# A decoder layer with mixture of experts: routing made inside the attention before it, and expert weights loaded into dead attention buffers

**Profiler page.** One profiled execution on the slowest core, in us unless ns is written; L12 is line 12 of the kernel. 1 busy time (PEld: TensorE's weight loads), 2 busy tenths in 40 slices (PEclk: granted clock), 3 DMA queues, 4 the chain that ended last, 5 costly groups with the idle time before them and its releaser, 6 DMA issues. The chain is left out here.

```text
span 1698.2 us, 30262 instructions
## 1 busy us (share of the span) xinstructions
PE 1468.4 (86%) x9810; PEld 1021.3 (60%) x9811; DVE 968.1 (57%) x2224; ACT 795.4 (47%) x1601; POOL 625.1 (37%) x668
## 2 busy tenths in 40 slices
PE   3899999999869999589999999983436999999994
PEld 2455565555458888455555555543434888788873
DVE  2677767777447776377777777746661222332321
ACT  1366555556624444146665565652323444444441
POOL 3354445433211110355554554324661222222221
PEclk9799999999979999789999999995557999999997
DMA  7432333323020000233233332304662233323324
GB/s 137 146 102 83 95 95 96 96 84 92 16 71 14 25 13 1 95 105 99 93 102 111 100 110 85 116 16 139 191 185 53 49 50 50 50 50 50 50 44 123
DMA packets 165137, 139.21 MB, mean 82 GB/s; under 512 B 46624, under 2 KB 158624, under 8 KB 164896
## 3 DMA queue, kind: packets, MB, share of 16 engines
q1 hardware_dynamic: 142528, 116.56, 23.2%
q0 software_dynamic: 13296, 17.77, 5.7%
q10 hardware_dynamic: 9200, 3.41, 1.1%
HBM read 88.69 MB, written 53.16 MB: 84 GB/s over the span
## 5 line engine op out<-in xcount | busy, mean ns | idle before, releaser
L651 DVE TENSOR_REDUCE self_maxes<-self_row 128x1 f32<-128x384 f32 (+3 forms) x352 | 213.2, 637 | 97.2 <-PE self_row L389 94.8
L651 DVE TENSOR_REDUCE ffn_maxes<-ffn_row 128x1 f32<-128x384 f32 (+3 forms) x352 | 213.4, 637 | 91.2 <-PE ffn_row L389 88.4
L538 ACT ACTIVATE self_probs<-self_key 128x512 f32<-128x512 f32 (+1 forms) x352 | 186.3, 558 | 101.0 <-PE self_key L401 97.5
L538 ACT ACTIVATE ffn_probs<-ffn_key 128x512 f32<-128x512 f32 (+1 forms) x352 | 186.1, 558 | 98.0 <-PE ffn_key L401 94.3
L1550 POOL DMA_INDIRECT result_rows<-x_sb,expert_meta x71 | 110.6, 1558 | 291.8 <-DVE x_sb L1646 256.5
L386 PE MATMUL self_row<-k_rows,self_q_rows 96*128 96x384 bf16 (+3 forms) x512 | 133.2, 313 | 20.7 <-DVE self_maxes L651 11.5
L386 PE MATMUL ffn_row<-k_rows,ffn_q_rows 96*128 96x384 bf16 (+3 forms) x512 | 132.6, 312 | 19.5 <-DVE ffn_maxes L651 12.2
L717 POOL TENSOR_SCALAR_AFFINE_SELECT self_probs<-self_probs 128x512 f32<-128x512 f32 x128 | 80.6, 636 | 164.8 <-ACT self_probs L538 164.8
L1613 ACT ACTIVATE x_sb<-expert_ht 128x512 f32<-128x512 f32 x71 | 42.5, 598 | 204.0 <-PE expert_ht L1576 204.0
L1602 PE MATMUL expert_out<-y_sb,x_sb 128*128 x568 | 134.1, 379 | 0.8 <-ACT x_sb L1613 0.8
L717 POOL TENSOR_SCALAR_AFFINE_SELECT ffn_probs<-ffn_probs 128x512 f32<-128x512 f32 x128 | 80.5, 637 | 144.3 <-ACT ffn_probs L538 144.3
(11 more groups left out here) (322 smaller groups left out, 3517.2 us busy)
## 6 DMA issues: line engine op xcount, KB each, us to landing
self_q_rows<-self_parts SPq DMA_DIRECT2D x192, 64.0 KB, 2.3
k_rows<-self_parts SPq DMA_DIRECT2D x192, 64.0 KB, 2.3
ffn_q_rows<-ffn_parts SPq DMA_DIRECT2D x192, 64.0 KB, 2.4
k_rows<-ffn_parts SPq DMA_DIRECT2D x192, 64.0 KB, 2.3
x_sb<-sorted_rows SPq DMA_DIRECT2D x71, 128.0 KB, 2.2
x_sb<-in_L_ffn_w_dram SPq DMA_DIRECT2D x32, 256.0 KB, 2.9
self_parts<-self_parts_q SPq DMA_DIRECT2D x16, 384.0 KB, 2.7
self_parts<-self_parts_k SPq DMA_DIRECT2D x16, 384.0 KB, 2.6
```

What stands on the lines that cost most here:

```text
L538: act.activation(probs[g % 2][:, at:at + len(heads) * n], key_ps[(u + g) % 2][:, 0:len(heads) * n], ACT.Exp, scale=DK ** -0.5).then_inc(ex ...
L651: dve.tensor_reduce(maxes[g % 2][:, heads[0]:heads[-1] + 1, qt], row_ps[step % ROW_BANKS][:, 0:len(heads) * n].rearrange("p (h n) -> p h n ...
```

**Starting point.**

| | before |
|---|---|
| median of 3 runs | 1701.02 us (1700.13 to 1706.64) |
| profiled execution, its own time | 1699.92 us |
| its span in the trace | 1698.2 us |
| TensorE matmul busy | 1468.4 us (86%) |
| VectorE busy | 968.1 us (57%) |
| ScalarE busy | 795.4 us (47%) |
| GpSimd busy | 625.1 us (37%) |

**Reference program.**

```python
x = x + self_attention(layernorm(x))                 # 16 heads of 16
x = x + cross_attention(layernorm(x), ctx, ctx)
h = layernorm(x, ln1_scale, ln1_shift)
y = x + attention(h, wq, wk, wv, wo, bo)             # 16 heads, causal
h = layernorm(y, ln2_scale, ln2_shift)
scores = h @ gate_w                                  # 4096 tokens x 8 experts
topk_scores, topk_idx = top_k(scores, 2)
topk_probs = softmax(topk_scores)
weight = sum(one_hot(topk_idx, 8) * topk_probs[..., None], axis=1)
e = silu(h @ w1[e]) * (h @ w2[e])                    # 256 -> 512, for each expert
out = sum_e(weight[:, e] * (e @ w3[e]))              # 512 -> 256
x = x + (y + out)
```

**Change tried.** The routing stage is gone. Its jobs are hooks of the second attention, two sequences behind the sequence whose scores are made; the pipeline gets one more body (TAIL) in which only the routing of the last sequence runs. Normalisation of the rows goes from VectorE to ScalarE, in place. A row carries its place and eight weights, zero for the experts that were not chosen, so both copies of a token are the same row; the experts stage picks the column by the tile's expert. The split of w1 and w2 is made in the cross attention, by ScalarE and GpSimd, four pieces in each sequence's body, and goes to DRAM; ScalarE's queue loads it back, 2 MB for each expert, into the place of attention buffers, when these are no longer read. w3 goes into the place of x. Buffers get fixed addresses for that.

```diff
 PLACE, WEIGHT = D, D + 1
-ROW = D + 2
+ROW = D + 1 + E_N
...
+PRO, FIRST, MID, LAST, DRAIN, TAIL = -1, 0, 1, NSEQ - 1, NSEQ, NSEQ + 1
...
+    (0, 0): [("rs0", -2, None)],
+    (0, 1): [("rs1", -2, None)],
+    (0, 2): [("rs2", -2, None)],
+    (0, 3): [("root", -2, None)],
+    (0, 5): [("out", -2, None)],
+    (0, 7): [("nm0", -2, None)],
+    (0, 8): [("nm1", -2, None)],
+    (0, 10): [("rt0", -2, 0)],
+    (1, 0): [("rt1", -2, 1)],
+    (1, 1): [("gt0", -2, 0)],
+    (1, 2): [("logits", -2, None)],
+    (1, 3): [("top", -2, None)],
+    (1, 4): [("top_at", -2, None)],
+    (1, 5): [("expert_of", -2, None)],
+    (1, 6): [("one_hot", -2, None), ("ratio", -2, None), ("w3", -2, None)],
+    (1, 7): [("chosen", -2, None)],
+    (1, 10): [("denom", -2, None)],
+    (2, 0): [("first", -2, None)],
+    (2, 1): [("second", -2, None)],
+    (2, 2): [("scaled", -2, None)],
+    (2, 3): [("dense", -2, None)],
+    (2, 4): [("cn0", -2, 0)],
+    (2, 5): [("base", -2, None)],
+    (2, 6): [("picked", -2, None)],
+    (2, 7): [("row_f", -2, None)],
+    (2, 8): [("row_of", -2, None)],
+    (2, 9): [("put0", -2, None)],
+    (3, 0): [("put1", -2, None)],
+    (3, 1): [("put2", -2, None)],
+    (3, 2): [("put3", -2, None)],
+    (3, 4): [("put4", -2, None)],
+    (3, 5): [("put5", -2, None)],
+    (3, 6): [("put6", -2, None)],
+    (3, 8): [("put7", -2, None)],
+}
+FFN_HOOKS = {at: ROUTE_HOOKS.get(at, []) + ATT_HOOKS.get(at, []) for at in sorted({*ATT_HOOKS, *ROUTE_HOOKS})}
+FFN_LAST = NSEQ + 1
...
-                                if job[:2] == "mt":
+                                if job == "out":
+                                    sp.wait_ge(stream_done, (b + 1) * 2)
+                                    sp.dma_start(out_dram[b * SEQ:(b + 1) * SEQ, :].rearrange("(t p) d -> p t d", p=P),
+                                                 x_sb[:, tiles(b), :]).then_inc(stream_out, 16)
+                                elif job == "w3":
+                                    sp.wait_ge(stream_out, (b + 1) * 16)
+                                    sp.dma_start(x_sb[:, tiles(b), :], w["w3"][b].rearrange("(c p) n -> p c n", p=P)).then_inc(expert_in, 16)
...
-                                if job[:2] == "ut":
+                                if job[:2] == "rt":
+                                    pe.wait_ge(rows_normed, (b + 1) * 2)
+                                    transposes(out, [rows_of(b)[:, t, k * P:(k + 1) * P] for t in range(TT)], full)
+                                elif job == "gt0":
+                                    pe.wait_ge(misc_free[1], turns.before(c, "rt1") + 1)
+                                    for t in range(TT):
+                                        for kc in range(KC):
+                                            mm = pe.matmul(out[:, t * E_N:(t + 1) * E_N], route_ht(kc)[:, t * P:(t + 1) * P], gate[:, kc, :],
+                                                           start=(kc == 0), stop=(kc == KC - 1), skip_group_check=True)
+                                    mm.then_inc(full, 1)
+                                elif job == "cn0":
+                                    pe.wait_ge(made, 3)
+                                    pe.wait_ge(route_steps, reached(b, "chosen"))
+                                    flat = chosen[:].rearrange("p t e -> p (t e)")
+                                    pe.matmul(out[:, 0:TT * E_N], before_bf[:], flat, start=True, stop=False, skip_group_check=True)
+                                    for t in range(TT):
+                                        for at in range(t + 1, TT + 1):
+                                            mm = pe.matmul(out[:, at * E_N:(at + 1) * E_N], ones_bf[:], chosen[:, t, :], start=False,
+                                                           stop=(t == TT - 1), skip_group_check=True)
+                                    mm.then_inc(full, 1)
+                                elif job[:2] == "ut":
...
-                                if bank is None or job[:2] in ("ut", "wo"):
+                                if job in ("nm0", "nm1"):
+                                    act.wait_ge(root_done, (b + 1) * 2)
+                                    for t in (0, 1) if job == "nm0" else (2, 3):
+                                        row = rows_of(b)[:, t, 0:D]
+                                        ins = act.activation(row, row, ACT.Identity, scale=rroot[:, t:t + 1], bias=rneg[:, t:t + 1])
+                                    ins.then_inc(rows_normed, 1)
+                                elif job == "ratio":
+                                    act.wait_ge(route_steps, reached(b, "diff"))
+                                    act.activation(ratio[:], diff[:], ACT.Exp).then_inc(ratio_done, 1)
...
-                                if job[:2] == "mt":
+                                if job[:2] == "rt":
+                                    act.wait_ge(low_done, min(c + 1, NSEQ) * 4)
+                                    act.activation(route_ht(k)[:], src[:], ACT.Identity, scale=ln2_scale[:, k:k + 1],
+                                                   bias=ln2_shift[:, k:k + 1]).then_inc(free, 1)
...
+                        if not first:
+                            load_experts(c, g)
+                def load_expert(e):
+                    act.dma_start(route["hidden"][:, e].bitcast(F32), split_dram[e]).then_inc(expert_in, 16)
+                def load_experts(c, g):
+                    if (c, g) == (NSEQ - 1, 1):
+                        act.wait_ge(misc_full[1], turns.before(c - 1, "v1") + 1)
+                        for half in range(2):
+                            act.wait_ge(parts_out[(NSEQ - 1) % 2][half], NSEQ // 2 * 32)
+                        load_expert(0)
+                        load_expert(1)
+                    if (c, g) == (NSEQ, 1):
+                        act.wait_ge(key_scores, NSEQ * NG * NU)
+                        load_expert(2)
+                        load_expert(6)
+                    if (c, g) == (NSEQ, 2):
+                        act.wait_ge(pv_done, NSEQ * NG)
+                        for e in (3, 4, 7):
+                            load_expert(e)
+                    if (c, g) == (NSEQ, 3):
+                        act.wait_ge(misc_full[1], turns.before(c, "wo1") + 1)
+                        load_expert(5)
+                each_body(act, body, last)
+                if not first:
+                    write_pads(act, range(E_N // 2, E_N))
...
+                def route_job(c, b, job):
...
+                    if job in ("rs0", "rs1"):
+                        if job == "rs0":
+                            wo_added(dve, c)
+                        for t in (0, 1) if job == "rs0" else (2, 3):
+                            ins = dve.bn_stats(rstats[:, t, :], tok[:, t, 0:D])
+                        if job == "rs1":
+                            ins.then_inc(route_steps, 1)
+                    elif job == "rs2":
+                        after_apart("bn")
+                        for t in range(TT):
+                            ins = dve.bn_aggr(rmv[:, t, :], rstats[:, t, :])
+                        ins.then_inc(route_steps, 1)
+                        after("mean")
+                        wait(dve, rows_normed, b * 2)
+                        dve.tensor_scalar(rneg[:], rmv[:, :, 0], -1.0, None, ALU.mult)
+                        dve.tensor_scalar(rvar[:], rmv[:, :, 1], EPS, None, ALU.add).then_inc(route_steps, 1)
...
+                        after_apart("top")
+                        for t in range(TT):
+                            ins = dve.max_index(top_at[:, t, :], top[:, t, :], logits[:, t, :])
+                        ins.then_inc(route_steps, 1)
+                        dve.tensor_tensor(diff[:], top[:, :, 1], top[:, :, 0], ALU.subtract).then_inc(route_steps, 1)
+                    elif job == "expert_of":
+                        after("top_at")
+                        dve.tensor_copy(expert_of[:], top_at[:, :, 0:2]).then_inc(route_steps, 1)
...
+                    elif job == "base":
+                        bank, turn = 0, turns.before(c, "cn0")
+                        dve.wait_ge(misc_full[bank], turn + 1)
+                        count = misc_ps[bank]
+                        dve.wait_ge(set_up, 2)
+                        dve.tensor_tensor(next_row[1 - b % 2][:], count[:, TT * E_N:(TT + 1) * E_N], next_row[b % 2][:], ALU.add)
+                        dve.tensor_tensor(base[:], count[:, 0:TT * E_N].rearrange("p (t e) -> p t e", t=TT),
+                                          next_row[b % 2][:].unsqueeze(1).to_broadcast([P, TT, E_N]), ALU.add).then_inc(misc_free[bank], 1)
...
+                    elif job == "dense":
+                        after("scaled")
+                        dve.tensor_tensor(tok[:, :, WEIGHT:WEIGHT + E_N], picked[:, :, 0, :], picked[:, :, 1, :], ALU.add).then_inc(route_steps, 1)
+                    elif job == "picked":
```

(101 more changed lines are left out.)

598 lines of the change are left out of this document (256 added, 342 removed).

**Outcome.** New time over old: 0.9777, so faster.

The kernel with the change took 1664.97 us, the median of four runs (1664.06 to 1666.99), for 1701.48 us before in the same runs: a ratio of 0.9777, 95% interval 0.9762 to 0.9793. The profiled execution took 1666.99 us, its span is 1665.2 us. That is 36.5 us less; the prediction was 1642 us, 59 us less, with a range of 1612 to 1672 us.

What follows compares the result with a forecast made beforehand. TensorE was taken to bound the attention but not the routing stage behind it. 1701 us less 96 us there, plus 37 us (27 in six bodies, 5 drain, 5 weight split), gave 1642 us, range 1612 to 1672.

Steps and rivals of the forecast that it cites:

- The stretch between attention and experts: Between second attention and experts: one sequence's routing stays, 40 us; 45 us taken with the weights, so 96 us go.
- The full bodies: Second attention's full bodies: moved routing adds 4.5 us to each of six, 27 us, with VectorE nearly filled.
- strongest slower way: Second and cross attention: VectorE and GpSimd become the limit, bodies grow 13 us, weights late; about 1715 us; slower 0.04.
- The last full body: Second attention's last full body: counted as one of six growing 4.5 us each.
- The drain: End of the second attention, behind its full bodies: 5 us given back.
- The split in the cross attention: Cross attention: splitting the expert weights there meets ScalarE at 88.83 of 220 us and costs 5 us.

**Why the prediction was right, and by how much it was off.**

The change made the kernel faster by 36.5 us (1664.97 us for 1701.48 us) because the routing of seven of eight sequences no longer runs alone between attention and experts: that stretch fell from 141.2 to 40.8 us. Of the 100 us that this gave, 67 us of the span went back in four places: 27 us in the attention's five full bodies, 20 us in its last full body, 10 us in its drain and 12 us in the experts, less 2 us at the start.

- **The stretch between attention and experts.** The prediction kept one sequence's chain, its eight scatters and the way to the first rows, 40 us, took 45 us to allow for the weights, and counted 96 us out. Measured are 40.8 us and 100.4 us out. The parts came out as the sum had them: 18.9 us to the first scatter (18 expected), 9.9 us of scatters (12), 12.0 us until the first expert transpose (10). The weights added nothing: the last of the six loads behind the last full body was issued at 1202.6 us and none took over 24.7 us, so all had landed before the last scatter was issued at 1230.4 us. The weight split was not what held the stage up: with it left out of the kernel before, at the same bytes, the stretch from the last projection to the first expert transpose still took 135.6 us of 144.9 us; the rest, some 91 us, is put down to the routing by difference, with the plain weight loads that ran beside it.
- **The full bodies.** Predicted were 27 us for six bodies, 4.5 us each. At full clock a body grew by 4.65 us (52.59 to 57.2 us): 3.0 us of TensorE work and 1.6 us of waits for VectorE, which was busy 45 to 46 us of 57 us. GpSimd's scatters, which the prediction's strongest slower way made the limit, made TensorE wait in none of the five bodies. Two of the five bodies took 1.4 and 2.7 us more than that, at a granted clock of 0.97 and 0.94.
- **The last full body: the step that failed.** The prediction counted this body as one of six at 4.5 us; it took 19.7 us more. It let the weight loads start some 12 us before the attention ends and asked only whether they would be late. It did not ask what they would do to the attention's own transfers. The loads of two experts, 4 MB, are issued in the last full body; the rows of q and k of 64 KB, issued behind them on the other queue, then landed in 12.7 to 13.4 us and not in 2.3 to 2.4 us, and TensorE stood still for 11.0 us, then worked on at half clock (0.50 from 1145 to 1155 us). With the two loads issued one body later the body took 48.5 us for 61.4 us, and the kernel 1656.4 us, a ratio of 0.9704 for 0.9777. The Trainium skill's page "DMA: Bandwidth & Descriptors", section "Queues, rings and completion order", says that each DMA engine takes turns between the queues that have work for it, a packet at a time. The trace fits sharing of that kind: between 1120 and 1160 us the profile counts 288 packets for the 4.19 MB of the loads' queue and 1898 for the 1.56 MB of SyncE's, 14.5 and 0.8 KB each, so the small transfers need more turns than the large ones, and they ended about with them; no run here shows the order of single packets.
- **The drain.** Predicted 5 us, measured 10.2 us. With no weight load beside the attention it stayed at 38.7 us (one run), so it is not the loads. TensorE is busy 8.4 us longer (31.67 for 23.23). In a full body at full clock the same routing jobs were 3.0 us of TensorE's work, so some 5 us of the 8.4, by this estimate, are the granted clock, which was 0.50 between 1180 and 1190 us and 1.00 in the whole drain before. The prediction had no term for a lower clock there.
- **The experts: not in the sum at all.** The diff puts one new instruction into the expert loop, a read of the tile's expert into a register of VectorE. The prediction does not speak of it and has no term for the experts at all, which puts it at nothing. The stage grew by 11.9 us. Without the read, all else as changed, it took 405.7 us for 421.8 us, and the kernel 1648.94 us, a ratio of 0.9665. The read stands between TensorE's product and the scaling of the result: VectorE waited 1.88 us for each scaling (125.9 us over 67 steps) for 1.06 us without it (70.9 us), and SyncE's queue, which loads the next metadata and behind it the next rows only when an earlier scatter has landed, waited 203 us for 186 us. So of 0.82 us that each step's scaling comes later, 0.23 us for each of 71 tiles (16.1 us) reached the stage's length.
- **The split in the cross attention.** Predicted +5 us; the part of the span up to the first of the five full bodies is 1.6 us shorter. ScalarE had the room: in 197 us of the cross attention it is busy 101 us, for 85 us before.

By the two profiles, 37 us had been allowed for the stages around the stretch and 67 us were needed. Two things that had no term in the sum make up most of the 30 us between: the weight loads in the last full body (12.9 us) and the experts (11.9 us). That the range held is due in part to its width, 30 us to either side.

What stays open: how the 1.6 us of waits in a full body and the clock that falls after them hang together was not tried; nor were the routing and the clock in the drain taken apart; nor was a kernel with the two loads later and the register read left out in one.

**What to carry to other kernels.**

Taking a serial stage into the shade of a stage that another engine limits pays what the stage took, less what it lengthens the other: here 100 us came out, and each undisturbed body at full clock grew by 4.65 us, more than the 3.0 us of work that the limiting engine got, because of new waits. What the sum does not show is to be looked for apart: a bulk load beside a pipeline can delay the pipeline's small transfers by nearly its own duration, here across two queues (13 us beside loads of 14.2 us), so put it where nothing small is awaited. Putting it later is not free either: with two loads later the kernel gained, with all eight at the end it took 1671.8 us in its one run, no less than with the change as it was, since the padding rows ahead of the first expert rows then landed in 19.9 us and not in 2.7 us. And an instruction added on an idle engine can cost time wherever that engine's result lets the next load start.

**What the runs showed of the hardware.**

Two 2 MB loads of 14.2 us raised the landing time of 64 KB transfers of another queue from 2.4 to 13.4 us. Between 1202.5 and 1222 us, with loads of the same size and the end of the scatters of one sequence, the DMA engines moved 420 GB/s (share 1.01), more than twice the 190 GB/s of the routing stage before. And TensorE's clock can fall to its lower level inside a stage in which it is busy 95% of the time. The busy time in rows of 4 us around such a dip, in the kernel after the change (columns: stretch, its length, busy us of PE, PEld, DVE, ACT and POOL with their instructions, granted clock, DMA share, GB/s):

```profile
990.00:994.00 4.00, 3.28 (x28) 1.74 (x26) 3.90 (x17) 2.01 (x5) 1.68 (x2) 1.00 0.28 85
994.00:998.00 4.00, 2.81 (x29) 1.15 (x27) 3.82 (x14) 3.40 (x8) 1.19 (x3) 1.00 0.41 135
998.00:1002.00 4.00, 3.62 (x32) 2.13 (x32) 3.52 (x7) 3.79 (x8) 4.00 (x5) 1.00 0.27 79
1002.00:1006.00 4.00, 3.34 (x27) 2.69 (x24) 2.55 (x4) 0.92 (x2) 3.69 (x6) 0.87 0.35 106
1006.00:1010.00 4.00, 4.00 (x20) 1.51 (x19) 2.50 (x17) 1.26 (x3) 1.98 (x2) 0.50 0.06 18
1010.00:1014.00 4.00, 4.00 (x29) 2.09 (x27) 2.95 (x9) 2.44 (x7) 0.63 (x1) 0.78 0.21 58
```

VectorE is full from 990 to 998 us with routing jobs, TensorE waits for it and is busy 3.28, 2.81, 3.62 and 3.34 of 4 us in four rows, and then the clock is 0.50 (1.2 of 2.4 GHz) for some 6 us. All five full bodies have waits of this kind; three have no dip.
